# A graph kernel's middle stage with statistics instructions, centred weights on raw rows, and rings of four tiles

**Trace summary.** The page is one execution under the profiler, slowest core; times in us unless marked ns, Lnnn a source line. Parts: engine busy times, 40 slices in busy tenths (PEclk is TensorE's granted clock), DMA queues, the critical chain, the costliest instruction groups (busy, mean ns, idle before and its releaser), DMA issues.

```text
span 1835.3 us, 57953 instructions
## 1 busy us (share of the span) xinstructions
PE 982.5 (54%) x16034; PEld 861.0 (47%) x16034; DVE 1393.5 (76%) x3746; ACT 907.0 (49%) x2770; POOL 1196.0 (65%) x1193
## 2 busy tenths in 40 slices
PE   0546777877777789376751455544444499300000
PEld 0335666766666778265541444444444488300000
DVE  2458999989889899899951454545554599699999
ACT  0277666666666433277772333333333323566663
POOL 0777777777777078555547777777777557744442
PEclk9978888888888999656675666666666699755555
DMA  2135555555455434266643444444444443233332
GB/s 59 37 66 116 123 129 122 126 119 124 117 119 121 107 94 103 85 198 204 201 167 73 103 101 110 100 109 101 109 101 108 100 111 103 79 103 112 105 112 81
DMA packets 278228, 204.61 MB, mean 111 GB/s; under 512 B 94470, under 2 KB 246461, under 8 KB 278142
## 3 DMA queue, kind: packets, MB, share of 16 engines
q1 hardware_dynamic: 238078, 167.44, 32.2%
q0 software_dynamic: 25088, 25.74, 8.3%
q10 hardware_dynamic: 14976, 10.39, 2.2%
HBM read 125.32 MB, written 77.73 MB: 111 GB/s over the span
## 4 chain that ended last, share of the span: by engine, by line
POOL 34%; DVE 22%; issue 21%; ACT 5%; PE 5%; DMA 4%; DVEq 3%; SPq 3%; POOLq 2%; ACTq 0%
POOL work L552 20%; POOL work L511 7%; POOL acc L302 6%; DVE work L1105 4%; DVE work L1090 3%; DMA work<-in_x 2%; DVE work L962 2%; PE bank L1161 2%; DVE work L1095 2%; DVEq L297 1%; DVE onehot L906 1%; DVE acc L1026 1%; ACT acc L640 1%; POOL work L540 1%; DVE work L963 1%
## 5 line engine op out<-in xcount | busy, mean ns | idle before, releaser
L1161 PE MATMUL bank<-steprow,onehot 128*128 128x65 bf16 (+1 forms) x14208 | 585.4, 207 | 315.7 <-DVE onehot L906 287.8
L1161 PEld LDWEIGHTS bank<-steprow,onehot 128*128 128x128 bf16 x14208 | 556.2, 107 | 344.8 <-DVE acc L302 190.6
L511 POOL DMA_INDIRECT work<-in_x,idx_now x392 | 425.0, 1084 | 166.4 <-issue 113.8
L552 POOL DMA_INDIRECT work<-hs_dram,idx_now x392 | 380.4, 970 | 132.8 <-issue 119.1
L906 DVE TENSOR_SCALAR onehot<-node_of,rel 128x512 bf16<-128x512 bf16 x768 | 254.6, 373 | 0.2 <-issue 0.2
L734 ACT ACTIVATE work<-work,ewe 128x64 f32<-128x64 f32 x392 | 98.9, 335 | 308.2 <-DMA work<-hs_dram,idx_now 308.2
L302 POOL TENSOR_TENSOR acc<-acc,work 128x260 f32 (+1 forms) x208 | 168.6, 810 | 118.5 <-ACT work L667 62.0
L934 DVE TENSOR_TENSOR work<-work 128x520 f32<-128x520 f32 x98 | 67.7, 691 | 233.5 <-ACT work L604 233.4
L302 DVE TENSOR_TENSOR acc<-acc,bank 128x260 f32 (+1 forms) x384 | 160.9, 419 | 60.2 <-issue 50.6
L927 DVE TENSOR_SCALAR onehot<-node_of,rel 128x512 bf16<-128x512 bf16 x416 | 200.7, 559 | 1.6 <-PE bank L1161 1.2
L667 ACT ACTIVATE work<-bank 128x260 f32<-128x260 f32 (+1 forms) x208 | 78.3, 385 | 157.2 <-PE bank L1161 126.0
(11 more groups left out here) (183 smaller groups left out, 1792.3 us busy)
## 6 DMA issues: line engine op xcount, KB each, us to landing
steprow<-rows_dram SPq DMA_DIRECT2D x488, 97.5 KB
rows_dram<-work SPq DMA_DIRECT2D x98, 390.0 KB, 3.8
x_dram<-work SPq DMA_DIRECT2D x49, 256.0 KB, 2.0
hs_dram<-work SPq DMA_DIRECT2D x49, 256.0 KB, 2.2
work<-x_dram SPq DMA_DIRECT2D x49, 256.0 KB, 2.7
work<-in_ef SPq DMA_DIRECT2D x97, 128.0 KB
work<-in_x SPq DMA_DIRECT2D x48, 256.0 KB, 2.8
out<-work SPq DMA_DIRECT2D x48, 256.0 KB, 2.2
```

Source lines behind the costliest of these rows:

```text
L511: nc.gpsimd.indirect_dma_start(g1[u][:, o:o + D], None, x[:, :], bass.IndirectOffsetOnAxis(ap=idx_now[u][:, n:n + 1], axis=0)).then_inc(s_ ...
L552: nc.gpsimd.indirect_dma_start(g3[u][:, n * D:(n + 1) * D], None, hs_d[:, :], bass.IndirectOffsetOnAxis(ap=idx_now[u][:, n:n + 1], axis=0) ...
L1161: last = T.matmul(u[:, q, 0:cols], onehot[:, n, t, q * P:(q + 1) * P], steprow[:, 4 * v + n, t, part, 0:cols], start=(t == 0 and part == 0 ...
```

**Old kernel.**

| what | value |
|---|---|
| time, median of 3 | 1833.46 us (1832.84 to 1834.75) |
| the profiled execution's own time | 1837.09 us |
| its span | 1835.3 us |
| busy in the whole span | PE 54%, PEld 47%, VectorE 76%, ScalarE 49%, GpSimd 65% |
| middle stage | about 752 to 957 us |
| one batch there (VectorE's L1026 at 853.10 and at 857.02) | 3.92 us |
| VectorE, one batch: L1026, L1032, L1034, L1040, L1042, L1048, L1055 | 0.68, 0.67, 0.90, 0.67, 0.77, 0.19, 0.37 us |
| ScalarE, one batch: L693, L700, L707, L717 (eight) | 0.63, 0.20, 0.58, 1.74 us |
| GpSimd, one batch: L533, L540 | 1.18, 1.04 us |
| TensorE, one batch: L1241, L1249 | 1.11, 2.08 us |

**Task.**

```python
def _layernorm(x, axis=-1, eps=1e-05):
    m = jnp.mean(x, axis=axis, keepdims=True)
    v = jnp.var(x, axis=axis, keepdims=True)
    return (x - m) / jnp.sqrt(v + eps)

# layer 0 ends with
    out = jax.nn.relu(agg @ W.T + b) + node_feats
# layer 1
    dinv = jnp.where(deg > 0, jax.lax.rsqrt(jnp.maximum(deg, 1e-12)), 0.0)
    norm = dinv[src] * ew * dinv[dst]
    h = x @ W.T
    msg = h[src] * norm[:, None]
    out = jax.ops.segment_sum(msg, dst, num_segments=N) + bias
    return jnp.where(out > 0, out, prelu_w * out)
# whole
    x = _layernorm(x + _L0_gnn_ref(x, edge_attr_64, src, dst, L0_gnn_W, L0_gnn_b), axis=-1)
    x = _layernorm(x + _L1_gnn_ref(x, edge_index, edge_weight, L1_gnn_W, L1_gnn_bias, L1_gnn_prelu_w), axis=-1)
```

**Modification.** Layer 0's weights and bias are halved in the setup, so that relu(...)/2 + x is half of the old sum; epsilon becomes a quarter, and the layer norm of the half sum is the same. VectorE writes this z into a tile of its own ring and takes mean and variance with bn_stats and bn_aggr. ScalarE makes 1/std as exp(-0.5 ln(var + eps)). TensorE multiplies the second weights once with a centring matrix and then transposes and multiplies the raw rows z, with no wait for the layer norm. The eviction's scale is dinv/std, made by GpSimd, and GpSimd also makes x1 by a subtraction and a product. The tiles of hs and x1 to be stored are in rings of four; the stores' lags go from 8 and 11 to 7 and 8.

```diff
+    same_half = (p[:, None] // D == p[None, :] // D) / D
+    kept = np.concatenate([ident, shift, ident - same_half], 1)
...
+        x1o = [*sq, *xds]
+        hso = [*hst, *[t[:, 0:8 * D] for t in rows3_w]]
...
-            staged(sp, (8, store_x1, 4), (11, store_h, 2), (0, load_x, 4))
+            staged(sp, (0, load_x, 4), (7, store_x1, 4), (8, store_h, 4))
...
-            def add_x(b, u, i):
-                pool.wait_ge(S["z1"], b + 1)
-                nc.gpsimd.tensor_tensor(nodes(b), nodes(b), xin[u].rearrange("p (n f) -> p n f", f=D), ALU.add).then_inc(S["z"], 1)
-
-            def x1_mul(b, u, i):
-                pool.wait_ge(S["z_rstd"], b + 1)
+            def node_scale(b, u, i):
+                pool.wait_ge(S["z_inv"], b + 1)
+                if not first(b, 4):
+                    pool.wait_ge(S["hs_out"], b - 3)
+                held(pool)
+                nc.gpsimd.tensor_tensor(hdv[u], inv[u], at(dinv[:, :], 8 * b, 8), ALU.mult).then_inc(S["z_hd"], 1)
+
+            def make_x1(b, u, i):
                 if not first(b, 4):
                     pool.wait_ge(s_x1st[u], 16 * i)
-                    pool.wait_ge(S["x1_t"], b - 3)
-                nc.gpsimd.tensor_tensor(x1s[u].rearrange("p (n f) -> p n f", f=D), nodes(b), by_node(rstd, b), ALU.mult).then_inc(S["x1m"], 1)
-            staged(pool, (0, add_x, 4), (6, x1_mul, 4))
+                z = x1s[u].rearrange("p (n f) -> p n f", f=D)
+                y = x1o[u].rearrange("p (n f) -> p n f", f=D)
+                nc.gpsimd.tensor_tensor(y, z, mv[u][:, :, 0].unsqueeze(2).broadcast_to([P, BATCH, D]), ALU.subtract).then_inc(S["zc"], 1)
+                pool.wait_ge(S["zc"], b + 1)
+                nc.gpsimd.tensor_tensor(y, y, inv[u].unsqueeze(2).broadcast_to([P, BATCH, D]), ALU.mult).then_inc(S["x1m"], 1)
+            staged(pool, (2, node_scale, 4), (2, make_x1, 4))
...
-            nc.scalar.preload_act_table_set("sqrt_and_others")
...
+            def inverse_z(b, u, i):
+
+                act.wait_ge(S["z_mv"], b + 1)
+                if not first(b, 4):
+                    act.wait_ge(S["x1m"], b - 3)
+                nc.scalar.activation(lnv[u % 2], mv[u][:, :, 1], ACT.Ln, bias=epsq).then_inc(S["z_ln"], 1)
+                act.wait_ge(S["z_ln"], b + 1)
+                nc.scalar.activation(inv[u], lnv[u % 2], ACT.Exp, scale=-0.5).then_inc(S["z_inv"], 1)
...
                 act.wait_ge(S["hsp"], b + 1)
-                if not first(b):
+                act.wait_ge(S["z_hd"], b + 1)
+                if not first(b, 4):
                     act.wait_ge(s_hsst[u], 16 * i)
-                    act.wait_ge(S["hs_acc"], b - 1)
-                held(act)
+                    act.wait_ge(S["hs_acc"], b - 3)
                 for n in range(BATCH):
-                    last = nc.scalar.activation(hst[u][:, n * D:(n + 1) * D], h_p[u][:, n * D:(n + 1) * D], ACT.Copy,
-                                                scale=at(dinv[:, :], BATCH * b + n))
+                    last = nc.scalar.activation(hso[u][:, n * D:(n + 1) * D], h_p[u % 2][:, n * D:(n + 1) * D], ACT.Copy,
+                                                scale=hdv[u][:, n:n + 1])
                 last.then_inc(S["hs_out"], 1)
-            staged(act, (2, square("z_cen", "z_sum2", "z_sq"), 2), (8, evac2, 2), (4, deviation("z_var", "z_std"), 2), (9, scale_h, 2))
+            staged(act, (2, inverse_z, 4), (3, scale_h, 4), (1, evac2, 2))
...
+            V.tensor_scalar(w0[:, :], w0[:, :], 0.5, None, ALU.mult)
+            V.tensor_scalar(b0r[:, 0:D], b0r[:, 0:D], 0.5, None, ALU.mult)
...
             def relu_x(b, u, i):
                 dve.wait_ge(s_xin[u], 16 * (i + 1) + (16 if isinstance(b, int) and b == CHUNKS - 1 else 0))
-                V.scalar_tensor_tensor(nodes(b), nodes(b), 0.0, xin[u].rearrange("p (n f) -> p n f", f=D), ALU.max, ALU.add).then_inc(S["z1"], 1)
-
-            def centre(ready, summed, done):
...
-            def variance(ready, summed, done):
...
-            def inverse(ready, done):
...
+                if not first(b, 4):
+                    dve.wait_ge(S["x1_t"], b - 3)
+                    dve.wait_ge(S["zc"], b - 3)
+                held(dve)
+                V.scalar_tensor_tensor(x1s[u].rearrange("p (n f) -> p n f", f=D), nodes(b), 0.0,
+                                       xin[u].rearrange("p (n f) -> p n f", f=D), ALU.max, ALU.add).then_inc(S["z"], 1)
+
+            def node_statistics(b, u, i):
+
+                dve.wait_ge(S["z"], b + 1)
+                if not first(b, 4):
+                    dve.wait_ge(S["x1m"], b - 3)
+                held(dve)
+                for n in range(BATCH):
+                    last = V.bn_stats(stats[u % 2][:, n, :], x1s[u][:, n * D:(n + 1) * D])
+                last.then_inc(S["z_st"], 1)
+                dve.wait_ge(S["z_st"], b + 1)
+                held(dve)
+                for n in range(BATCH):
+                    last = V.bn_aggr(mv[u][:, n, :], stats[u % 2][:, n, :])
+                last.then_inc(S["z_mv"], 1)
...
-                V.tensor_copy(nodes(b), hst[u].rearrange("p (n f) -> p n f", f=D)).then_inc(S["hs_acc"], 1)
-            staged(dve, (0, relu_x, 4), (3, variance("z_sq", "z_sum2", "z_var"), 2), (1, centre("z", "z_sum", "z_cen"), 2),
-                   (5, inverse("z_std", "z_rstd"), 2), (10, keep_h, 2))
+                V.tensor_copy(nodes(b), hso[u].rearrange("p (n f) -> p n f", f=D)).then_inc(S["hs_acc"], 1)
+            staged(dve, (1, node_statistics, 4), (0, relu_x, 4), (5, keep_h, 4))
...
+            T.matmul(bank[4][:, 0:P], centring, w1[:, :], start=True, stop=True).then_inc(S["w1_c"], 1)
+            pe.wait_ge(S["w1_ready"], 1)
+
             def transpose2(b, u4, i):
-                pe.wait_ge(S["x1m"], b + 1)
+                pe.wait_ge(S["z"], b + 1)
...
-            staged(pe, (7, transpose2, 4), (8, product2, 2))
+            staged(pe, (2, product2, 2), (0, transpose2, 4))
```

More of the change, by code:

```diff
@@ L69, in constants @@
     shift[p[:64], p[:64] + 64] = 1.0
-    kept = np.concatenate([ident, shift], 1)
+    same_half = (p[:, None] // D == p[None, :] // D) / D
+    kept = np.concatenate([ident, shift, ident - same_half], 1)
     i = np.arange(HALF_BLOCKS)
@@ L99, in gnn_kernel @@
         accn = acc_t[:, :].rearrange("p (n r) -> p n r", r=R)
-        kept = sb("kept", [P, 256])
+        kept = sb("kept", [P, 384])
         ident = kept[:, 0:128]
         shift = kept[:, 128:256]
+        centring = kept[:, 256:384]
         nident = sb("nident", [P, P])
@@ L211, in gnn_kernel @@
         stats = [cb.take(8 * 6).rearrange("p (n s) -> p n s", s=6) for _ in range(2)]
-        mv = [cb.take(8 * 2).rearrange("p (n s) -> p n s", s=2) for _ in range(2)]
-        inv = [cb.take(8) for _ in range(2)]
+        mv = [cb.take(8 * 2).rearrange("p (n s) -> p n s", s=2) for _ in range(4)]
+        inv = [cb.take(8) for _ in range(4)]
         lnv = [cb.take(8) for _ in range(2)]
+        hdv = [cb.take(8) for _ in range(4)]
+        epsq = cb.take(1)
         epst, omslo = cb.take(1), cb.take(1)
@@ L232, in gnn_kernel @@
         tables acc_init tr m_ready colmax max_ready z_ready relu_ready exp_ready sum_ready mex_ready den_ready rc_ln
-        rc_ready q_ready w_ready captured fix_row fix_pe fix_q fix_a fix_store deg_max dinv_sqrt z1 z z_sum z_cen z_sq
-        z_sum2 z_var z_std z_rstd x1_t x1_tc hsp hs_out hs_acc x1m p3_clear o_sc o_b o_neg o_y o_z o_st o_mv o_ln o_inv o_out""".split()
+        rc_ready q_ready w_ready captured fix_row fix_pe fix_q fix_a fix_store deg_max dinv_ln dinv_sqrt dinv_ready w1_c w1_ready z z_st z_mv z_ln z_inv z_hd zc
+        x1_t x1_tc hsp hs_out hs_acc x1m p3_clear o_sc o_b o_neg o_y o_z o_st o_mv o_ln o_inv o_out""".split()
         S = {n: sem("s_" + n) for n in names}
@@ L246, in gnn_kernel @@
         s_x1st = [sem(f"s_x1_stored{u}") for u in range(4)]
-        s_hsst = [sem(f"s_hs_stored{u}") for u in range(2)]
+        s_hsst = [sem(f"s_hs_stored{u}") for u in range(4)]
         s_g3 = [sem(f"s_gath3_{u}") for u in range(4)]
@@ L458, in store_x1 @@
                 sp.wait_ge(S["x1m"], b + 1)
-                sp.dma_start(own_view(x1_d, b), x1s[u].rearrange("p (n f) -> p n f", f=D)).then_inc(s_x1st[u], 16)
+                sp.dma_start(own_view(x1_d, b), x1o[u].rearrange("p (n f) -> p n f", f=D)).then_inc(s_x1st[u], 16)
             def store_h(b, u, i):
                 sp.wait_ge(S["hs_out"], b + 1)
-                sp.dma_start(own_view(hs_d, b), hst[u].rearrange("p (n f) -> p n f", f=D)).then_inc(s_hsst[u], 16)
+                sp.dma_start(own_view(hs_d, b), hso[u].rearrange("p (n f) -> p n f", f=D)).then_inc(s_hsst[u], 16)
             sp.wait_ge(ph[0]["added"], STEPS)
-            staged(sp, (8, store_x1, 4), (11, store_h, 2), (0, load_x, 4))
+            staged(sp, (0, load_x, 4), (7, store_x1, 4), (8, store_h, 4))
             def next_idx(c, u, i):
@@ L529, in by_node @@
                 return t[:, bass.ds(8 * b, 8)].unsqueeze(2).broadcast_to([P, 8, D])
```

(50 more changed lines are left out.)

**Effect.** Run time went down by 2.5%.

The changed kernel took 1787.01 us (1785.78 to 1791.25) against 1834.11 us of the kernel before in the same comparison: ratio 0.9747, 95% interval 0.9728 to 0.9765, or 47 us less.

What follows compares the result with a forecast made beforehand. The prediction took VectorE as the middle stage's limit, with ScalarE becoming an equal one; 38 us from 49 turns at 3.15 instead of 3.92 us plus 5 us of drain made 43 us less: 1790 us, range 1779 to 1804.

Steps and rivals of the forecast that it cites:

- VectorE is the limit before and after: Middle stage of 49 batches: VectorE bounds it, 19.66 of 20 us busy before, and needs 3.0 us a batch after.
- ScalarE would be an equal limit and cost 0.1 to 0.15 us of coupling: Middle stage: ScalarE needs 2.85 us a batch plus waits, equal to VectorE as limit; coupling of the two adds 0.1 to 0.15.
- predicted turn of 3.15 us: Middle stage: one batch takes 3.15 us instead of 3.92, with 0.1 to 0.15 for coupling between VectorE and ScalarE.
- list of 3.0 us: VectorE's work per batch: statistics 1.10, aggregations 0.65, about 0.2 of wait, first sum 0.68, copy 0.37.
- The sum with relu at 0.68 us: VectorE's first sum of each batch in the middle stage, counted at 0.68 us.
- 38 us from the turns: Middle stage: 49 batches, each 0.77 us shorter, make 38 us less.
- 5 us from a shorter pipeline: End of the middle stage: the pipeline is some turns shorter and drains about 5 us sooner.
- GpSimd 2.4 us: Middle stage: GpSimd does two products of about 1.05 us and a small one, 2.4 us a batch.
- transfers 2.4 us: Middle stage: the DMA transfers need 0.61 x 3.92, or 2.4 us a batch.
- rings of four with a turn of slack: Middle stage: all rings of four tiles leave a turn of slack.
- TensorE's order: Middle stage: TensorE's transposition ahead of each product fits, the more so at a higher clock; no size given.
- The slower ending, rings that tie engines together: GpSimd's dependent pair and low-clock TensorE tie the rings together: turn 4.1 us, 9 us more, 1842 us; slower 0.03.

**Why the prediction was right, and which of its terms were not.**

**Main cause.** The kernel became 47 us faster (1834.1 to 1787.0 us) because VectorE, which sets the turn of the middle stage, has 0.85 us less to do in each batch: 3.92 us before, 3.07 us after, from start to start. 0.94 of it is the centring and the reciprocal that left VectorE, 0.28 the statistics instructions in place of two reductions and a scaling; 0.33 was given back by a slower sum and 0.04 by the copy. With the subtraction put back on VectorE the turn grew to 3.34 us, 48 turns took 159.6 us as against 146.2 us, and the kernel took 1800.0 us. With TensorE back on normalised rows, and VectorE's list the same, 48 turns took 145.4 us and the kernel 1794.0 us. The 49 batches at 0.85 us make 41.7 us of the 48.2 us by which the stage became shorter (from 205.6 to 157.4 us, first sum to next gather); the other 6.5 us go with the shorter pipeline, which drains sooner.

**VectorE is the limit before and after: right.** It was busy 19.66 of 20 us before and 18.97 after, and waits for nobody in the steady part of the changed kernel.

**ScalarE would be an equal limit and cost 0.1 to 0.15 us of coupling: wrong in this kernel.** ScalarE is busy 2.74 us of each turn (17.86 of 20 us) and waits 9.2 us in 30 batches, 0.31 us a batch, for VectorE's statistics. That the predicted turn of 3.15 us was near 3.07 us is in part luck, since three errors nearly cancel. The list of 3.0 us was added up from durations and a wait; from start to start the same instructions with an undisturbed sum take 0.60 + 1.81 + 0.33 = 2.74 us, 0.26 less. The sum was disturbed, 0.33 more. The coupling of up to 0.15 us didn't appear. By these numbers, and as an estimate, an undisturbed sum would have left VectorE and ScalarE at 2.74 us each, so that the two limits are as near to each other as was forecast.

**The sum with relu at 0.68 us: wrong, 1.01 us.** While GpSimd's second product runs, the sum doesn't end until 0.55 us after it: product 851.44 to 852.48, sum 852.02 to 853.03. Where the product ended before the sum began, as with the subtraction put back on VectorE, the sum took 0.68 us. The kernel before shows the same on its centring (GpSimd 855.11 to 856.15, centring 855.79 to 856.69) and even on a scaling with one input, of eight elements a partition, which takes 0.77 us beside GpSimd's addition and ends with it (855.17 and 855.14), and 0.30 us at its shortest. The Trainium skill, "SBUF — State Buffer", section "Who interferes with whom", states that a VectorE instruction with two SBUF inputs contends with a GpSimd instruction that reads SBUF, that the port pair they share is an exclusive lock, and that the order of issue decides who blocks. The trace agrees: 0.55 us after GpSimd's end is about what an undisturbed sum takes (0.60 us from start to start), whatever the overlap. The changed kernel's own list without this conflict was not run. With two tiles for hs GpSimd's product ran earlier, the sum took 0.76 to 0.85 us and the steady turn 2.96 us instead of 3.07; the kernel was slower all the same (1797.3 us), with a drain of 16.8 us.

**38 us from the turns and 5 us from a shorter pipeline: near as a sum, but not where the trace shows them.** Counted as the prediction does, by 49 steady turns, it was 41.7 and 6.5 us. In the trace, the time from first to last sum went from 178.6 to 146.2 us, 32.4 us less, and the time from the last sum to the next stage's first gather from 27.0 to 11.2 us, 15.8 us less. The steady 3.92 us doesn't hold for all turns: the first ten before took 29.9 us together, since their lagged instructions had nothing to do yet, and the mean of the 48 turns is 3.72 us. What those turns left out came back as drain. When the last sum started, ten batches were still to be scaled; after the change, three. These groups of the two drains show it, 80 scalings of 128x64 before:

```profile
L717 ACT ACTIVATE work<-bank,dinv 128x64 f32<-128x64 f32 x80 | 19.2, 510 | 0.0
```

and 24 after:

```profile
L726 ACT ACTIVATE work<-bank,work 128x64 f32<-128x64 f32 x24 | 5.1, 352 | 0.0
```

Eight make a batch. The ten batches took 2.3 us each and the three 2.1 us each, and 3.1 and 4.3 us more passed from the last scaling's end to the first gather. Ten against three batches was readable from the lags of 9 and 3. With ScalarE's lags three longer (TensorE on normalised rows) the drain took 16.4 us instead of 11.2.

**GpSimd 2.4 us, transfers 2.4 us, rings of four with a turn of slack, TensorE's order: right.** GpSimd was busy 16.02 of 20 us, 2.46 us a turn; the DMA share of 0.77 times 3.07 is 2.36 us; no engine of the changed kernel waits for a landing in the steady part. TensorE's granted clock rose from 0.67 to 1.00, and its eight products of a batch went from 2.08 to 1.06 us, but it waits 1.5 us in each turn for VectorE's sum, so that the clock did not shorten the turn.

**The slower ending, rings that tie engines together: not in this kernel, but near.** With two tiles for hs and the stores at their old lags and place, the same VectorE list took 2033.8 us: the store of hs stood in SyncE's queue behind a store of x1 of a later batch, and one turn took 8.35 us. With two tiles and the new lags it was 1797.3 us, 10 us above the changed kernel. And in the kernel before, the statistics instructions alone gained nothing (1834.6 us), since the load of x stood behind the stores; with the load ahead of them the kernel took 1822.8 us. So with the old pipeline the order of the queue decided whether what VectorE saves shows in the time. The changed kernel with only the old order of load and stores, and four tiles, was not run; how much of its gain hangs on the order stays open.

**What to carry to other kernels.**

Count an engine's turn from start to start in the timeline, and count fill and drain from the lags, in batches in flight: the saving of a steady turn times all batches is right only for turns, fill and drain together. When the busiest engine's list is cut, look next at what sits in one in-order queue: a load behind stores that wait for later engines makes a loop of its own length over the number of batches it spans (7.56 us over two batches), and a lag that fitted a long pipeline can close a loop in a short one. Put work moved to GpSimd beside the VectorE instructions that kept their time here (bn_stats, bn_aggr, reductions), not beside sums of two tiles, copies or scalings.

**What the runs showed of the hardware.**

- A two-input VectorE instruction of 128x512 that meets a GpSimd product takes 0.76, 0.85, 0.90, 1.01 or 1.43 us instead of 0.68, by how much of the product is still to run; it ends about 0.55 us after the product in each case. Eight bn_stats beside a GpSimd product kept their 1.10 us, eight bn_aggr their 0.64 and a reduction its 0.67.
- One input is no protection: a copy of 128x512 ended 0.28 us after GpSimd's product (0.50 us instead of 0.37, with the statistics in the kernel before), and 0.29 us after it in the drain of the kernel with two tiles for hs, where it took 1.01 us:

```profile
901.68 1.04 POOL L555 TENSOR_TENSOR work<-work 128x512 f32<-128x512 f32 x1
...
902.00 1.01 DVE L1062 COPY acc<-work 128x512 f32<-128x512 f32 x1 [1.46 <-ACT work L726]
```

- GpSimd is held up in the same way: its addition, begun at 852.63 us while VectorE's centring ran (852.36 to 853.05), took 1.45 us instead of the 1.18 us of the kernel before.
- TensorE's granted clock was 1.00 with 9.55 to 11.12 us of matmul in 20 us after the change, and 0.67 with 13.52 us before (860 to 880 us): more instructions in the same time (84 against 63), each shorter.
- In the middle stage the stores of x1 and hs landed after 2.9 and 3.1 us at a DMA share of 0.77, against 2.0 and 2.2 us at 0.61 before. The share alone doesn't do it: with two tiles for hs it was 0.83 and they landed after 2.0 and 2.3 us. What does is open.
